# A reordered four-engine schedule in which ScalarE weighs the expert rows and GpSimd adds them and normalises the values

## The edit

The expert rows are no longer weighed and added by VectorE (eight operations of 128x128 for a block). ScalarE multiplies the gathered rows by their gates in place (eight copies with a scale of 128x128), and GpSimd adds the two sets to the output (two additions of 128x512). The product of the values with their inverse norms moves from VectorE to GpSimd, behind GpSimd's second pattern product and ahead of the first sum of squares. VectorE now waits for that product of the block before ahead of overwriting the inverse norms. The orders of all engines within a step are changed as well. The diff is cut to its core.

```diff
+ScalarE (new):
+            def weigh_rows(k):
+                g, at = k // GROUP, combine_order.index(k)
+                act.wait_ge(got_landed.of(at), got_landed.value(at))
+                act.wait_ge(gates_step.sem, gates_step.value(g))
+                for choice in range(2):
+                    for t in range(T):
+                        tile = k % GROUP * T + t
+                        act.activation(got_at(at)[:, choice, t, :], got_at(at)[:, choice, t, :], ACT.Copy,
+                                       scale=gates[:, g % GS, choice, tile:tile + 1]).then_inc(rows_weighed.sem, 1)
...
+GpSimd (new):
+            def normalise_values(k):
+                pool.wait_ge(rnorm_made.sem, rnorm_made.value(k))
+                pool.wait_ge(qkv_ready.sem, qkv_ready.value(k))
+                if k >= 2:
+                    pool.wait_ge(pool_prod.sem, pool_prod.value(k - 2))
+                    pool.wait_ge(phase_ready.sem, phase_ready.value(k - 2))
+                    pool.wait_ge(v_copied.sem, v_copied.value(k - 2))
+                tt(vT[:, k % 2].rearrange("p t d j -> p t j d"),
+                   qkv[:, :, 2 * C:QKV].rearrange("p t (g d) -> p t g d", d=HD),
+                   rnorm[:].rearrange("p (t g) -> p t g", t=T)[:, :, 2 * NH:3 * NH].unsqueeze(3).to_broadcast([P, T, NH, HD]),
+                   ALU.mult, v_ready)
...
+            def add_rows(k):
+                at = combine_order.index(k)
+                pool.wait_ge(attn_added.sem, attn_added.value(k))
+                for choice in range(2):
+                    pool.wait_ge(rows_weighed.sem, rows_weighed.value(at, (choice + 1) * T))
+                    if choice == 1:
+                        pool.wait_ge(added_step.sem, added_step.value(at, 1))
+                    tt(yacc[:, k % YS], yacc[:, k % YS], got_at(at)[:, choice], ALU.add, added_step)
...
 GpSimd, order of a step:
+                for b in gathered_at.get(k, [])[0:1]:
+                    gather(b)
                 if exists(k):
                     products(k, ("pattern", 2))
                 scatter_part(k, 0)
-                for b in gathered_at.get(k, [])[0:1]:
-                    gather(b)
                 if exists(k):
                     products(k, ("pattern", 5))
                 if exists(n):
+                    normalise_values(n)
+                if exists(n):
                     sum_squares(n, sq1_ready, sum1_ready)
+                for b in gathered_at.get(k, [])[1:3]:
+                    gather(b)
                 scatter_part(k, 1)
                 if exists(n):
                     sum_squares(n, sq2_ready, sum2_ready)
-                for b in gathered_at.get(k, [])[1:3]:
-                    gather(b)
+                scatter_part(k, 2)
                 if exists(k):
                     products(k, ("weighted", 4))
+                for b in combined_at.get(k, [])[0:1]:
+                    add_rows(b)
+                if exists(k):
                     products(k, ("weighted", 5))
-                scatter_part(k, 2)
+                if exists(k):
+                    products(k, ("weighted", 6))
+                for b in combined_at.get(k, [])[1:]:
+                    add_rows(b)
                 scatter_part(k, 3)
-                if exists(k):
-                    products(k, ("weighted", 6))
...
 VectorE (normalise):
                 dve.wait_ge(norm_ready.sem, norm_ready.value(k))
+                if k >= 1:
+                    dve.wait_ge(v_ready.sem, v_ready.value(k - 1))
                 dve.reciprocal(rnorm[:], norm[:]).then_inc(rnorm_made.sem, 1)
...
-                tt(vT[:, k % 2].rearrange("p t d j -> p t j d"),
-                   qkv[:, :, 2 * C:QKV].rearrange("p t (g d) -> p t g d", d=HD),
-                   rn[:, :, 2 * NH:3 * NH].unsqueeze(3).to_broadcast([P, T, NH, HD]), ALU.mult, v_ready)
...
-            def combine(k):
...
-                        dve.scalar_tensor_tensor(yacc[:, k % YS, t, :], got_at(at)[:, choice, t, :],
-                                                 gates[:, g % GS, choice, tile:tile + 1], yacc[:, k % YS, t, :],
-                                                 ALU.mult, ALU.add).then_inc(added_step.sem, 1)
...
 VectorE, order of a step:
                     products(k, ("pattern", 0))
+                if exists(k):
+                    sums(k, ("pattern", 0))
                 if routed is not None:
                     route(routed)
+                if exists(o):
+                    sums(o, ("weighted", 6))
                 if exists(j):
                     layer_norm_stats(j)
-                if exists(o):
-                    sums(o, ("weighted", 6))
-                if exists(k):
-                    sums(k, ("pattern", 0))
...
                     products(k, ("pattern", 1))
+                if exists(o):
+                    clip_and_mix(o)
                 if routed is not None:
                     row_numbers(routed)
-                if exists(o):
-                    clip_and_mix(o)
                 if exists(n) and exists(k):
                     normalise(n)
-                if exists(k):
-                    sums(k, ("pattern", 2))
-                if exists(k):
-                    products(k, ("pattern", 3))
                 if exists(j):
                     invert_sd(j)
+                if exists(k):
+                    products(k, ("pattern", 3))
+                if routed is not None:
+                    route_gates(routed)
                 if exists(o):
                     measure(o)
                 if exists(k):
+                    sums(k, ("pattern", 2))
+                if exists(k):
                     sums(k, ("pattern", 1))
-                if exists(k):
-                    sums(k, ("pattern", 3))
                 if exists(n) and exists(k):
                     spread(n)
                 if exists(k):
                     products(k, ("pattern", 4))
+                if exists(k):
+                    sums(k, ("pattern", 3))
...
-                for b in combined_at.get(k, [])[0:1]:
-                    combine(b)
...
-                if routed is not None:
-                    route_gates(routed)
...
-                for b in combined_at.get(k, [])[1:]:
-                    combine(b)
...
 TensorE, order of a step (what moves):
                 if exists(k):
-                    k_operands(k, 1)
+                    q_operands(k, 1)
                 if routed is not None:
...
                     sum_rows(routed)
+                if exists(k):
+                    k_operands(k, 1)
+                tiles(k, 0, 1)
+                if exists(k):
+                    k_operands(k, 2)
                 if routed is not None:
                     rank_rows(routed)
...
+                if exists(k):
+                    k_operands(k, 3)
                 if exists(o):
...
                     mix_circuits(o)
-                tiles(k, 3, 4)
+                tiles(k, 2, 3)
                 if exists(n) and exists(k):
                     control_tiles(n)
+                tiles(k, 3, 4)
+                if exists(k):
+                    q_operands(k, 3)
                 if exists(n) and exists(k):
                     target_tiles(n)
...
                     turn_m(o)
-                if exists(k):
-                    k_operands(k, 3)
-                tiles(k, 4, 5)
                 if exists(o):
                     project_out(o)
+                tiles(k, 4, 5)
...
                 tiles(k, 5, 6)
+                if exists(j):
+                    score(j)
...
 ScalarE, order of a step (what moves):
+                if exists(k):
+                    copy_tile(k, 1)
                 if routed is not None:
                     copy_sums(routed)
...
+                if exists(n) and exists(k):
+                    norm_sqrt(n)
+                if exists(k):
+                    copy_v(k)
...
+                if exists(k):
+                    copy_tile(k, 3)
                 tiles(k, 2, 3)
-                tiles(k, 3, 4)
                 if exists(n) and exists(k):
                     control0(n)
...
+                if exists(n):
+                    turn(n)
+                if exists(n):
+                    control2(n)
+                if exists(k):
+                    score_exp(k)
+                if exists(n):
+                    pass_last(n)
                 if exists(j):
                     copy_xT(j)
...
                 if exists(k):
                     amplitude(k)
+                for b in combined_at.get(k, [])[0:1]:
+                    weigh_rows(b)
+                for b in combined_at.get(k, [])[1:]:
+                    weigh_rows(b)
                 if exists(k):
                     abs_sign(k, 0)
```

More of the change, by code:

```diff
@@ L414, in build @@
         hidden_ready = signal("hidden_ready", HC)
-        added_step = signal("added_step", 2 * T)
+        added_step = signal("added_step", 2)
+        rows_weighed = signal("rows_weighed", 2 * T)
         block = ctx.enter_context(nc.Block())
```

(101 more changed lines are left out.)

## What the kernel has to compute

```python
def reference(x, ...):                      # x: (16, 512, 128), float32
    xn = _layernorm(x)
    return x + attn(xn) + ffn(xn)

def attn(xn):                               # 8 heads of 16, per token; 4 circuits
    q, k, v = split(xn @ W_qkv.T + b_qkv)
    qq, kq, vq = [z / norm(z) * exp(1j * phases) for z in (q, k, v)]
    q_ent, k_ent = entangle(qq), entangle(kq)   # three depths, along the heads
    for c in range(4):
        pattern = einsum('bsid,bsjd->bsij', conj(qa), ka)
        scores = abs(pattern) ** 2 * SCALING
        amps = sqrt(softmax(scores) + 1e-12)
        weighted = einsum('bsij,bsjd->bsid', amps, vq)
        final += sup_w[c] * corrected(weighted * coh)   # amplitude clipped to 1e-6..1
    return real(final) @ W_out.T + b_out

def ffn(xn):                                # 8 experts, the best 2 for each token
    topk_scores, topk_idx = top_k(xn @ Wg, 2)
    cw = softmax(topk_scores), scattered to the experts
    for e in range(8):
        y += cw[:, e:e+1] * (gelu(xn @ W1[e] + b1[e]) @ W2[e] + b2[e])
    return y
```

## Where the time went without the edit

| | before |
|---|---|
| median of three runs (lowest to highest) | 1520.07 us (1517.04 to 1521.86) |
| profiled execution: its own time / its span | 1518.64 us / 1516.9 us |
| granted TensorE clock, mean | 0.881 of full speed |
| TensorE matmul busy | 1118.7 us (74%) |
| VectorE busy | 1257.8 us (83%) |
| ScalarE busy | 799.7 us (53%) |
| GpSimd busy | 764.1 us (50%) |
| one step, from the 1st to the 16th reciprocal of the norms (50.9 to 1359.0 us) / 15 | 87.2 us |

### Its profile

One profiled execution on the slowest core, in us unless ns is written; L12 is line 12 of the kernel. 1 busy time (PEld: TensorE's weight loads), 2 busy tenths in 40 slices (PEclk: granted clock), 3 DMA queues, 4 the chain that ended last, 5 costly groups with the idle time before them and its releaser, 6 DMA issues.

```text
span 1516.9 us, 19541 instructions
## 1 busy us (share of the span) xinstructions
PE 1118.7 (74%) x6049; PEld 867.6 (57%) x6049; DVE 1257.8 (83%) x1530; ACT 799.7 (53%) x1626; POOL 764.1 (50%) x596
## 2 busy tenths in 40 slices
PE   4476687968878797867969696784977878597734
PEld 2335475856657575655747475572755657475632
DVE  4634989898987998878988989696789998799975
ACT  3424466575646565464656656373545657365321
POOL 2073433365654455375455445647724545554683
PEclk9966798999989998888989899797989989899867
DMA  7333232342525252241423334152332516242111
GB/s 214 99 99 94 56 107 76 102 130 57 148 63 150 56 153 78 81 139 53 149 78 109 87 101 120 39 163 74 114 98 56 147 44 180 53 136 79 32 38 35
DMA packets 111559, 147.40 MB, mean 97 GB/s; under 512 B 15776, under 2 KB 85088, under 8 KB 110944
## 3 DMA queue, kind: packets, MB, share of 16 engines
q1 hardware_dynamic: 102240, 125.15, 27.6%
q0 software_dynamic: 8192, 16.79, 3.4%
q10 hardware_dynamic: 1024, 4.20, 2.1%
HBM read 113.95 MB, written 32.14 MB: 96 GB/s over the span
## 4 chain that ended last, share of the span: by engine, by line
PE 51%; POOL 13%; issue 12%; ACT 11%; DVE 10%; DMA 2%; SPq 1%; ACTq 0%; DVEq 0%; POOLq 0%
PE ps_t L739 8%; PE ps_r L788 8%; PE ps_h L660 7%; PE ps_f L668 6%; PE ps_q L739 6%; PE ps_t L746 4%; POOL prod L1276 3%; PE ps_k L726 3%; POOL rows_in L1302 3%; POOL got L1317 3%; POOL sqx L1267 2%; ACT hid L1124 2%; DVE pat L1697 1%; POOL prod L1284 1%; DVE xy L1489 1%
## 5 line engine op out<-in xcount | busy, mean ns | idle before, releaser
L1284 POOL TENSOR_TENSOR prod<-expo,vT 128x512 f32<-128x512 f32 x192 | 237.1, 1269 | 138.4 <-DVE u L1697 98.0
L788 PE MATMUL ps_r<-sqx,mats 128*128 128x512 f32 x256 | 163.8, 773 | 186.1 <-POOL sqx L1267 164.7
L1276 POOL TENSOR_TENSOR prod<-kq 128x1024 f32<-128x1024 f32 x64 | 150.0, 2366 | 291.7 <-ACT kq L1059 291.6
L1124 ACT ACTIVATE hid<-ps_h,w_tile 128x128 f32<-128x128 f32 x624 | 178.0, 370 | 145.7 <-PE ps_h L660 144.5
L660 PEld LDWEIGHTS ps_h<-turned,w_tile 128*128 128x128 f32 x1248 | 173.3, 208 | 79.1 <-issue 54.2
L1697 DVE TENSOR_REDUCE pat<-prod 128x128 f32<-128x2048 f32 x96 | 217.1, 2276 | 0.5
L660 PE MATMUL ps_h<-turned,w_tile 128*128 128x128 f32 x1248 | 182.4, 293 | 39.5 <-issue 19.9
L788 PEld LDWEIGHTS ps_r<-sqx,mats 128*128 128x128 f32 x256 | 54.2, 235 | 244.5 <-POOL sqx L1267 170.2
L1267 POOL TENSOR_TENSOR sqx<-sqx,sqy 128x512 f32<-128x512 f32 x64 | 87.3, 1384 | 204.6 <-ACT sqy L1039 143.7
L1673 DVE TENSOR_TENSOR prod<-expo,ps_v 128x2048 f32<-128x2048 f32 x80 | 180.7, 2280 | 7.8 <-PE ps_t L739 6.3
L1668 DVE TENSOR_TENSOR prod<-ps_q,kq 128x1024 f32<-128x1024 f32 x128 | 150.4, 1216 | 38.4 <-PE ps_q L844 21.4
(11 more groups left out here) (267 smaller groups left out, 2130.8 us busy)
## 6 DMA issues: line engine op xcount, KB each, us to landing
w_tile<-w_cat SPq DMA_DIRECT2D x156, 514.0 KB
x_tile<-rows_in SPq DMA_DIRECT2D x156, 64.0 KB, 2.8
rows_out<-turned SPq DMA_DIRECT2D x156, 64.0 KB
rows_in<-u SPq DMA_DIRECT2D x2, 2496.0 KB, 11.9
yacc<-in_L_attn_query_dram SPq DMA_DIRECT2D x16, 256.0 KB, 4.3
out_dram<-yacc SPq DMA_DIRECT2D x16, 256.0 KB, 3.1
x_sb<-in_L_attn_query_dram SPq DMA_DIRECT2D x11, 256.0 KB, 4.2
b_tile<-b_parts SPq DMA_DIRECT2D x156, 0.8 KB
```

What stands on the lines that cost most here:

```text
L788: nc.tensor.matmul(ps_r[:, bank, :], m, sqx[:, g, :], start=True, stop=True).then_inc(sig.sem, 1)
L1124: act.activation(hid[:, n % 2, c, :], ps_h[:, c, :], ACT.Gelu, bias=w_tile[:, n % WS, HID + HC * C + c:HID + HC * C + c + 1]).then_inc(hid ...
L1276: last = pool.tensor_tensor(set_of(2, part), q, other, ALU.mult)
L1284: last = pool.tensor_tensor(dst[:, at], w[:, at], v[:, at], ALU.mult)
```

## Forecast, written ahead of the run

VectorE was taken as busiest, with TensorE's in-order list taking over as the limit. Of 56 us at most moved off VectorE about half was expected to reach the end: 1520 - 30 = 1490 us, range 1460 to 1526 us.

## Timing with the edit

Change in run time: -4.7%.

The kernel after takes 1448.04 us (median of three runs, 1447.38 to 1448.54) against 1520.07 us before: a ratio of 0.9528, 95% interval 0.9503 to 0.9554, or 72 us less.

The account below looks back on a forecast made before the run.

Parts of the forecast that it names:

- The limit: VectorE busiest at 83% of an 87.2 us step, but 10% of the chain of waits against TensorE's 51%.
- half reaches the end: Of at most 56 us taken off VectorE, about half shortens the kernel, as TensorE's in-order list takes over: 30 us.
- one weighing on ScalarE: Eight 128x128 copies a block, some 370 ns each, about 3 us, in ScalarE's wait of about 11 us a step; no cost.
- 3.8 us a block on GpSimd: GpSimd gains two additions and one product of 128x512 at 1269 ns; more if the strided product is slower.
- 39 us for the rows: Gated additions taken off VectorE: 34.3 us for 112 of the 128 operations, about 39 us for all.
- The value product: Taken off VectorE, 17.3 us; on GpSimd it falls ahead of the first sum of squares.
- the term for the new order: No gain of its own was given to the reordered lists; they were named only among reasons for expecting about half.
- moves waits about: The new order shifts waits, one reason only about half of 56 us reaches the end; no separate size.
- 56 us at most: Total saving if all work taken off VectorE, rows and value product, 3.5 us a block, reached the end.
- The rival that was named: GpSimd becomes the limit, delaying sums of squares and weighted products 5 us a step: about 1544 us; slower by over 0.3%: 0.19.

## Review

### Why the forecast had the direction and not the size

**The main cause.** The 72 us have two parts of about equal size, and the second needs the first. The new order with all work left on VectorE took 1481.9 us, 37 us less than before. The moved work in the old order took 1520.95 us, no change (ratio 1.0017, 0.9995 to 1.0038). In the new order the same moves gained another 34 us. In the old lists the time freed on VectorE turned into waits, above all for TensorE's entangling products (59.1 us in all); in the new lists that wait is 14.6 us, and part of the time freed reaches the end.

**The limit was read rightly, but for the old order only.** The forecast said that VectorE was the busiest engine but held only 10% of the chain of waits, TensorE 51%, so that part of the time saved, about half of 56 us, would be lost to TensorE. With the moves alone VectorE worked 44.4 us less and all of it was lost: VectorE's wait for the products that TensorE makes of the sums of squares (the grown products) rose from 32.4 to 59.1 us, and the chain was still 51% TensorE. In the old order "half reaches the end" was too high; the chain of before, with its 10%, was the better guide. In the new order the forecast's reason failed: TensorE's list did not take over as the limit. Its share of the chain fell to 40%, and VectorE's rose to 19%.

**What was moved was costed nearly rightly at the new places.** The forecast had about 370 ns for one weighing on ScalarE, and 386 ns was measured; it had 3.8 us a block on GpSimd, and two additions of 1.27 us and a product of 1.14 us make 3.7 us. VectorE's side was costed at 39 us for the rows, as before; in the new order, left on VectorE, they take 63.6 us of it. ScalarE's copies cost nothing that can be seen as a wait: the copies stand in its long pause ahead of its first sign (of the weighted sums, in `u_sgn`), which is 144.1 us after against 178.5 us before and 179.8 us in the new order with the rows left on VectorE. That is about the 34 us of copies. The value product was in the sum with 17.3 us and is worth about 2 us, which is not clear of noise: with it alone put back on VectorE the kernel took 1450.3 us. With the rows alone put back it took 1482.6 us, so the rows are the 34 us.

**The step that failed is the term for the new order.** The forecast gave it none: it wrote that the order "moves waits about" and put it among the losses, so that its sum was "56 us at most". The order measured 37 us alone and 73 us with the moves in place (1521 to 1448 us), and the 72 us measured exceed that ceiling by 16 us. The diff and the waits of before had the signs. VectorE waited 25.1 us for the router's scores and 21.4 us for the query operands, and in TensorE's list both stood behind the sums over the weighted products. In the timeline of TensorE before, the scores come after 7.07 us of sums and the query operands after another 3.72 us of sums, three projections and a tile:

```profile
794.05 7.07 PE L739 MATMUL ps_q<-prod,ident 128*128 128x256 f32 x32
...
802.07 0.96 PE L697 MATMUL ps_t<-w_gate,xnT 128*128 128x8 f32 x8
803.30 3.72 PE L739 MATMUL ps_t<-prod,ident 128*128 128x256 f32 x16 [0.28 <-DVE scores L1535]
...
812.85 0.27 PE L843 MATMUL ps_q<-ident,fxyT 128*128 128x128 f32 x1
```

and after, in the same part of a step, the scores are ahead of the grown products, and the query operands ahead of the tile:

```profile
753.32 1.30 PE L698 MATMUL ps_t<-w_gate,xnT 128*128 128x8 f32 x8
754.47 1.96 PE L789 MATMUL ps_r<-sqx,mats 128*128 128x512 f32 x4
...
774.64 0.27 PE L844 MATMUL ps_q<-ident,fxyT 128*128 128x128 f32 x1
```

VectorE's wait for the scores on that bank is gone and that for the query operands is 5.5 us. Against it, TensorE now waits 64.3 us, ahead of the scores, for ScalarE's copy of the normalised tokens. With only TensorE's and ScalarE's lists new, and the work moved, the kernel took 1491 us, 30 us less than in the old order. VectorE's two waits came to 46.5 us before. In the same kernel TensorE's wait for the sums of squares fell from 170.6 to 63.6 us, and no run separates what each of them gives.

**Most of the rest of the order's gain is GpSimd's list.** Before, eight gathers could stand between its two pattern products, and the sums of squares come behind the second; now those gathers stand ahead of the first. With TensorE's, ScalarE's and GpSimd's lists new the kernel took 1462.7 us, 28 us less than with the first two; VectorE's wait for the grown products fell from 31.7 to 11.7 us and that for GpSimd's weighted products from 31.2 to 5.4 us. VectorE's own list gives the last 11 to 15 us. With the work moved and GpSimd's and VectorE's lists new, but those of TensorE and ScalarE old, nothing was gained (1520.2 us): GpSimd still waited 276.0 us for the key operands that TensorE makes and ScalarE copies.

**The rival that was named** (GpSimd becomes the limit and the sums of squares come later, 1544 us) did not come about: TensorE waited 164.7 us for them before and 41.2 us after. With the moves alone, in the old order, its mechanism was there in small: that wait rose to 170.6 us, and the moves gained nothing, but they lost nothing either.

**What stays open.** Which of the single swaps in TensorE's and ScalarE's lists gives the 30 us is not settled. The one that was tried by itself, the fourth tile of key operands made early, made the kernel 10 us slower. New lists for TensorE or for ScalarE alone were not tried, nor the single swaps of GpSimd's list.

Left on VectorE, the rows cost 63.6 us in the new order and 38.7 us before, because their place there falls beside work of GpSimd (the last section). So a part of the 34 us that the moves gain may be time that the new order itself had added. No kernel with the rows at another place of VectorE's new list was run.

The granted TensorE clock is 0.900 after and 0.881 before; in the profiled executions of the other kernels it is 0.895 to 0.904 where the time fell and 0.876 to 0.886 where it did not. How much of the gain is the clock's, and how much of the clock comes from TensorE's shorter waits, is not separated; TensorE's matmuls were busy 19.5 us less.

### What to carry to other kernels

When a diff moves work and reorders the lists too, give the order a term of its own: for each wait of the busiest engine, look in the releasing engine's list for what stands ahead of the instruction waited for, and whether the diff moves it. If the chain of waits hardly touches the busiest engine, work taken off it alone may be worth nothing, as here with 10%. Gains of order in several lists are not to be added: here two lists gave 30 us, the two others nothing, and all four 73 us.

### What the runs showed of the hardware

Some operations of VectorE and GpSimd's products hold each other up in these traces, and the one that begins second waits for the other. Two such operations of VectorE are the clip of `u` (128x2048) and, behind it, its multiplication with the signs (128x2048); both fall beside GpSimd's two pattern products. Timeline of VectorE and of GpSimd before (start us, duration us):

```profile
742.22 2.76 DVE L1768 TENSOR_SCALAR u<-u 128x2048 f32<-128x2048 f32 x1 [0.64 <-ACT u L1107]
745.01 2.29 DVE L1489 TENSOR_TENSOR u<-u,u_sgn 128x2048 f32<-128x2048 f32 x1
```

```profile
739.23 4.66 POOL L1276 TENSOR_TENSOR prod<-kq 128x1024 f32<-128x1024 f32 x2 [11.52 <-ACT kq L1059]
```

and after:

```profile
707.29 1.22 DVE L1807 TENSOR_SCALAR u<-u 128x2048 f32<-128x2048 f32 x1
708.54 4.32 DVE L1532 TENSOR_TENSOR u<-u,u_sgn 128x2048 f32<-128x2048 f32 x1
```

```profile
707.36 3.35 POOL L1291 TENSOR_TENSOR prod<-kq 128x1024 f32<-128x1024 f32 x1
710.87 2.87 POOL L1329 DMA_INDIRECT rows_in<-xn,row_of  x1 [0.16 <-issue]
```

Before, the clip begins within GpSimd's products and takes 2.76 us, its median in that kernel; it ends 1.1 us after them. After, the clip begins 0.07 us ahead of GpSimd's second product and takes its 1.22 us, and it is the product that is late: 3.35 us, where the median is 2.36 us. The multiplication then begins within that product and takes 4.32 us, its median after, against 2.29 us before. It ends about 2.1 us after GpSimd's product does (710.71 us), as if it had begun only then. Clip and multiplication together went from 73.6 to 86.7 us, so about 13 us of the 56 us were given back here.

The additions of the rows, left on VectorE in the new order, took 592 ns each and not 376 ns. That is why moving them frees more of VectorE there than their 39 us of before would say: its busy time was 1268.8 us with them and 1209.2 us without, 59.6 us less, of which 34 us reached the end. The delay does not go by the size of VectorE's operation: in the kernel with the fourth tile of key operands made earlier, a product of 128x4 took 5.56 us once, beside three products of GpSimd in a row, and 0.16 us at its median.

The Trainium skill, "SBUF — State Buffer", section "Who interferes with whom", says that a VectorE instruction with two SBUF inputs contends with a GpSimd instruction that reads SBUF, and that the issue order, not the shape of the operation, decides who blocks. The trace agrees: 4.32 us against 2.29 us for the multiplication that began second, and, for the order of issue, 3.35 us against 2.36 us for GpSimd's product where the clip, which has a single input, had begun first. The first indirect DMA issue behind the product took 2.87 us against 0.96 us for later ones, and it stands beside the same multiplication.
